# The fourteen middle attention pairs written out on TensorE, VectorE and ScalarE

## The edit

On the three engines the loop over the seven passes is replaced by straight code for the pairs 1 to 14, with the pair's number a constant. Semaphore counts to wait for are then constants too, where the loop worked them out from its counter. GpSimd (`tiles(pool, NPAIR - 4, stage)`) and SyncE (two loops over `pair_rows`) are left as they are.

```diff
@@ ScalarE
         pair(0, 0, first=True)
-        with act.Fori(0, NPAIR // 2 - 1) as i:
-            for p in range(2):
-                pair(2 * i + 1 + p, 1 - p)
+        for m in range(1, NPAIR - 1):
+            pair(m, m % 2)
         pair(NPAIR - 1, 1, last=True)
@@ TensorE
         pair(0, 0, first=True)
-        with pe.Fori(0, NPAIR // 2 - 1) as i:
-            for p in range(2):
-                pair(2 * i + 1 + p, 1 - p)
+        for m in range(1, NPAIR - 1):
+            pair(m, m % 2)
         pair(NPAIR - 1, 1, last=True, beside=lambda kt: out_tile(kt - 2) if kt >= 2 else None)
@@ VectorE
         pair(0, first=True)
-        with dve.Fori(0, NPAIR // 2 - 1) as i:
-            for p in range(2):
-                pair(2 * i + 1 + p)
+        for m in range(1, NPAIR - 1):
+            pair(m)
         pair(NPAIR - 1, last=True)
```

## What the kernel has to compute

```python
B, S, HIDDEN, N_HEAD = 2, 2048, 256, 16            # HEAD_DIM = 16
xn = layernorm(x)
# attention
q, k, v = split(xn @ w_qkv.T); q, k = rope(q, k)
scores = einsum('bhqd,bhkd->bhqk', q, k)           # no scale, no mask
attn = softmax(scores) @ v
# mixture of experts: 8 experts, the best 2 of each token, hidden 1024
xf = layernorm(xn, ln_g, ln_b)
gate = softmax(top_k(xf @ router_w, 2))
moe = sum over the 2 experts: gate * expert(xf)    # layernorm, silu-gated products, Wo
out = x + attn @ w_out.T + moe
```

## The kernel as it stood

| what | value |
|---|---|
| time, median of 3 runs | 2646.78 us |
| profiled execution: time / span | 2639.02 / 2637.2 us |
| TensorE busy | 2503.0 us, 95%, 13494 matmuls |
| VectorE busy | 1958.8 us, 74%, 3866 instructions |
| ScalarE busy | 1300.6 us, 49%, 1627 instructions |
| instruction fetch queues (q8, q14) | 1.62 and 0.83 MB in 99 and 101 packets |
| maxima's reductions (L1250) | 2048, 683 ns each, 1286.3 us |
| exponentials (L658) | 1024, 1022 ns each, 992.8 us |
| chain that ended last, by engine | PE 81%, DVE 11%, issue 3% |

### One profiled run, no edit

The page is one execution under the profiler, slowest core; times in us unless marked ns, Lnnn a source line. Parts: engine busy times, 40 slices in busy tenths (PEclk is TensorE's granted clock), DMA queues, the critical chain, the costliest instruction groups (busy, mean ns, idle before and its releaser), DMA issues.

```text
span 2637.2 us, 44576 instructions
## 1 busy us (share of the span) xinstructions
PE 2503.0 (95%) x13494; PEld 1448.3 (55%) x13494; DVE 1958.8 (74%) x3866; ACT 1300.6 (49%) x1627; POOL 279.1 (11%) x364
## 2 busy tenths in 40 slices
PE   5769999999999999999999999999999999999999
PEld 4437888888888887434334334333433433433435
DVE  6764555555555555898888888888889889889874
ACT  3621111111111111277766767767767767767774
POOL 0270000000000001001001001000100104413400
PEclk9889999999999999599999999999989999999999
DMA  7036444544455451000000000000100002201201
GB/s 254 34 124 215 170 171 172 181 169 167 170 182 181 167 172 43 1 1 2 2 3 1 2 3 1 2 2 1 49 19 1 2 2 34 33 8 28 33 1 65
DMA packets 125352, 189.16 MB, mean 72 GB/s; under 512 B 18368, under 2 KB 101216, under 8 KB 125024
## 3 DMA queue, kind: packets, MB, share of 16 engines
q1 hardware_dynamic: 112864, 169.89, 18.7%
q0 software_dynamic: 12288, 16.82, 3.2%
HBM read 153.05 MB, written 33.10 MB: 71 GB/s over the span
## 4 chain that ended last, share of the span: by engine, by line
PE 81%; DVE 11%; issue 3%; POOL 3%; ACT 1%; SPq 1%; DMA 1%; ACTq 0%; DVEq 0%; POOLq 0%
PE bank L862 20%; PE bank L888 19%; PE sc L793 15%; PE bank L804 10%; DVE r L1250 10%; PE bank L793 5%; PE sc L873 4%; PE bank L846 3%; POOL slot_rows L459 1%; PE sc L738 1%; POOL slot_rows L465 1%; PE bank L856 1%; PE sc L778 1%; PE sc L940 1%; PE bank L733 0%
## 5 line engine op out<-in xcount | busy, mean ns | idle before, releaser
L1250 DVE TENSOR_REDUCE r<-bank 128x1 f32<-128x512 f32 x2048 | 1286.3, 683 | 189.1 <-PE bank L862 188.6
L658 ACT ACTIVATE r<-sc 128x1024 f32<-128x1024 f32 x1024 | 992.8, 1022 | 309.1 <-PE sc L873 306.3
L862 PE MATMUL bank<-turned 48*128 48x512 f32 x2048 | 799.0, 488 | 46.8 <-issue 15.8
L862 PEld LDWEIGHTS bank<-turned 48*128 48x128 f32 x2048 | 329.5, 190 | 719.0 <-DVE r L1250 599.4
L888 PE MATMUL bank<-r 128*17 128x512 f32 x4096 | 549.8, 609 | 0.1
L873 PE MATMUL sc<-turned 50*128 50x512 f32 x2048 | 494.1, 423 | 2.0 <-ACT r L658 2.0
L630 ACT ACTIVATE r<-r 128x512 f32<-128x512 f32 x156 | 98.4, 631 | 674.0 <-DVE r L1187 674.0
L793 PE MATMUL sc<-r 128*128 128x256 f32 x1872 | 425.3, 380 | 2.2 <-ACT r L619 2.2
L793 PEld LDWEIGHTS sc<-r 128*128 128x128 f32 x1872 | 356.9, 191 | 51.6 <-ACT r L619 2.9
L804 PE MATMUL bank<-r 128*128 128x256 f32 x1248 | 275.8, 379 | 2.2 <-DVE r L1201 2.2
L873 PEld LDWEIGHTS sc<-turned 50*128 50x128 f32 x2048 | 244.5, 189 | 37.2 <-ACT r L658 24.8
(11 more groups left out here) (145 smaller groups left out, 1268.0 us busy)
## 6 DMA issues: line engine op xcount, KB each, us to landing
r<-in_L_ffn_W_dram SPq DMA_DIRECT2D x78, 1024.0 KB, 6.5
r<-in_L_ffn_Wo_dram SPq DMA_DIRECT2D x39, 1024.0 KB, 5.4
slot_rows<-qk SPq DMA_DIRECT2D x13, 771.0 KB, 15.5
r<-slot_rows SPq DMA_DIRECT2D x39, 256.0 KB, 5.3
slot_out<-r SPq DMA_DIRECT2D x39, 256.0 KB, 2.2
r<-in_L_attn_x_dram SPq DMA_DIRECT2D x4, 1024.0 KB, 11.0
qk<-in_L_attn_x_dram SPq DMA_DIRECT2D x4, 1024.0 KB, 9.5
out_dram<-qk SPq DMA_DIRECT2D x16, 256.0 KB, 2.1
```

Of the source, the lines that this page charges most:

```text
L658: nc.scalar.activation(pexp[kt % 2][s], sc[s], ACT.Exp).then_inc(s_exp, 1)
L862: mm(dst, qT[p][r * HR:r * HR + SROWS, q0:q0 + P], kT[p][r * HR:r * HR + SROWS, k * 512:(k + 1) * 512], start=True, stop=True).then_inc(s_ ...
L1250: V.tensor_reduce(mx[:, r, t, k:k + 1], bank[held], AX_X, ALU.max).then_inc(s_mr, 1)
```

## Forecast, written ahead of the run

The prediction saw a ring of TensorE and VectorE, with TensorE nearly full and stopped at six jumps back. Five jumps at 7.1 us and one at 3.3 make 39 us: 2646.8 - 39 = 2608 us, between 2598 and 2622.

## Timing with the edit

Change in run time: -1.8%.

The changed kernel takes 2598.36 us, median of five runs (2595.47 to 2601.61), against 2646.78 us: 0.9824 of the time before, with a 95% interval of 0.9803 to 0.9845, or 48.4 us less. Its profiled execution took 2597.47 us, with a span of 2595.6 us where the span before was 2637.2.

A forecast was written before the change was run, and what follows sets the result against it.

The forecast's parts named there:

- The jumps were the cost: Attention loop: its cost is seen at six jumps back, where TensorE waits for issue, 39 us in all.
- The slow clock as the larger part: TensorE after a stop: half the clock, eight value matmuls take 1.91 us instead of 1.05; the waits themselves are 15.8 us.
- The jumps on the three engines taken as one: TensorE, VectorE and ScalarE loops: the change removes all six jumps on the three at once, 39 us together.
- No price for fetching straight code: Pairs written out: fresh code costs nothing; the rival, a stop in each of fourteen pairs, gives 2707 us, slower at 0.03.
- Nothing for the worked-out counts: Semaphore waits in the loop: their register arithmetic goes away, counted as no gain.
- The loops of GpSimd and SyncE stay hidden: GpSimd and SyncE work a pair ahead, so their remaining loops were expected to stay hidden; no size given.
- five jumps at 7.1 us and one at 3.3: Loop's jumps back: progress lost per jump, read from ScalarE's work in stretches of the profile, 39 us together.
- the 39 us: Whole predicted saving from removing the six jumps, taken off 2646.8 us to give 2608 us.

## Afterwards

### Why the prediction held, and where its sum was short

The forecast was 2608 us, between 2598 and 2622; measured were 2598.36 us, at the lower edge. The main cause of the gain is that TensorE no longer stops six times in the attention loop. Each stop cost its own 2.4 to 2.8 us, and behind it the granted clock was at half, 1.2 GHz: in the profiled execution for some 10 us in four places, 14 us in one and 3 us in the last. Of the 48.4 us, about 3 are what looping cost TensorE outside the jumps, most likely the semaphore counts it worked out; the rest is (48.4 - 3) / 6 = 7.6 us per jump.

- **The jumps were the cost: right, and shown.** With the loop kept but only one jump instead of six, the kernel took 2610.06 us, and its one jump cost 8.1 us. With six gaps of 2.04 us made by a wait for ScalarE, and no jump in the straight code of the three engines, the kernel took 2649.3 us, 1.0021 of the time before the change. So it is the gap that costs, and the jump only in that it makes one.
- **The slow clock as the larger part: right.** Gaps of "issue" were 15.8 us in the profile before; between the profiled executions the span fell by 41.6 us (2637.2 to 2595.6), with some 3 us of looping outside the jumps that leaves about 23 us for the clock and refilling. With the six added gaps of the straight kernel cut from 2.04 to 0.74 us they still cost 31 us, although all the waiting in them comes to 8.8 us.
- **The jumps on the three engines taken as one: too coarse.** The prediction gave the six jumps one price and removed them on the three engines at once, without saying on which engine they count. With TensorE alone looping the kernel took 2645.28 us, the whole cost. With TensorE straight and the other two looping it took 2628.64, so that 30 us came back: VectorE's own gap of 2.05 us per jump, hidden until then behind TensorE's, stopped TensorE by up to 1.9 us through the banks it reads. With ScalarE alone looping it took 2598.7 us: that loop costs nothing by itself. A gap that is hidden today sets the time once the gap in front of it is gone.
- **No price for fetching straight code: right.** The clock is 1.00 and VectorE busy 172 of 192 us in the stretches of straight code, as in the first pass of the loop, and less is fetched than before (1.28 and 0.39 MB instead of 1.62 and 0.83). The Trainium skill, "Runtime: NRT & Kernel Launch", section "Instruction fetch mechanics", says that a taken branch to a page outside the current ones stalls for a fetch, while straight code is fetched ahead. This trace agrees, with six gaps of 2.44 to 2.75 us at the jumps and none put down to issue on TensorE's matmuls without them; and from 1376 to 1386 us, around the first jump, 7 GB/s were moved where the changed kernel moves 2. How much of a gap is the fetch and how much the branch itself, no run separates.
- **Nothing for the worked-out counts: a small term missed.** In the kernel with one jump, looping cost 2.8 us outside the jump, spread over twelve pairs; for fourteen that is about 3 us, an estimate from one execution each. It is TensorE's loop: in the 184 us ahead of the first jump the kernel with TensorE alone looping falls 0.5 us behind the straight one, and the one with VectorE and ScalarE looping not at all. That it is the counts is the likely reading and was not tested apart.
- **The loops of GpSimd and SyncE stay hidden: right.** They were left as loops, and no wait of TensorE's matmuls on either is left among its waits.
- **The size: short by a fifth, by two terms.** The sum took five jumps at 7.1 us and one at 3.3 from one execution, and took the 39 us off the median. That execution was a short one: 2639.02 us, 7.8 below the median, its last jump with one slow group of value matmuls where the five others had two. Other executions of the same kernel took 2635.39 us at a mean granted clock of 0.967 and 2655.59 us at 0.959, and over the 35 beside the experiments the longer ones have the lower clock on the whole. Between the profiled executions the saving was 41.6 us; between the medians, 48.4. So of the 9.4 us missing, about 6.8 come from pricing a jump, whose stretch at half clock varies from execution to execution, by one trace and subtracting that from a median of others, and the other 2.6 are the cost of looping outside the jumps, for which the sum had nothing.

### What to carry to other kernels

Where TensorE is nearly full, look at what follows a gap and not only at its length: compare the same matmul group ahead of it and behind it. In this kernel a jump back on TensorE, or on an engine that hands its buffers back with little slack (VectorE, busy 90%), was such a gap; on an engine with slack (ScalarE, 73%) it was free and its loop could stay. When the price varies between executions, take the profiled execution's own time as the base of the sum, or scale it to the median: 2639 - 39 = 2600 us here, against 2597.47 us in the profiled execution of the changed kernel.

### What the runs showed that was not expected

Where the straight kernel was given six gaps of 0.74 us, on a TensorE that was otherwise busy 98% of the time, half clock followed in five places of six, for an estimated 4 to 5 us of lost time each ((31 - 8.8) / 5 = 4.4). In the remaining place, the first, the clock stayed at full speed after a gap of the same length. In all six, two waits for scores of some 0.56 and 0.19 us came right behind the gap, so that TensorE stood for 1.5 us within 3 us. The gaps of up to 0.5 us that the changed kernel still has, 16 of them in 1344 us, left the clock at 1.00 throughout. What decides between the two was not settled. An added gap of 2.04 us cost 8.5 us on average (51 / 6), more than four times its length; in the profiled execution that was about 7 us in five places and 15 us in one, where the clock stayed at half for 31 us. Why that stretch was so long is open.
